# Moving the fourth unit's up products ahead of the first unit's last down product, and one VectorE split ahead of the gate factors

## Chip, core and metric

One Trainium2 (trn2) chip, one core of it. The metric is the device time of one execution in microseconds (us). The kernel before takes 157.17 us, the median of 3 runs (157.0 to 157.17 us).

## What is computed

`x` is 8 batches of 128 tokens with 128 values each, all float32. A mixture of eight routed experts and one shared expert is added to it:

```python
g = einsum('bsd,edf->ebsf', h, Wg);  u = einsum('bsd,edf->ebsf', h, Wu)   
expert_output = einsum('be,ebsd->bsd', gating_probs, einsum('ebsf,efd->ebsd', silu(g) * u, Wd))
shared = (silu(h @ Sg) * (h @ Su)) @ Sd
out = x + (1 - sg) * expert_output + sg * shared                             # sg: one number per batch
```

## The kernel before

**Splits.** Each float32 operand is split into a rounded part ("hi", rounded to the matmul's own type) and the rest ("lo" = value minus hi). A product is then three matmuls: hi by hi, hi by lo and lo by hi. Each is 128x128 weights against 512 columns.

**Units.** The tokens lie in two halves of 512 columns, and F = 512 is cut into four slices of 128. One expert is thus 8 units (`UNITS`), unit k having slice f = k % 4 and half h = k // 4. The shared expert goes first (lines 543 to 609), then the eight routed ones (`routed_expert`, L611). A unit passes these stations:

- PE (TensorE): gate product, three matmuls into `g_ps` (L578, L580, L583), then up product, three matmuls into `u_ps` (L591, L592, L594). For the shared expert's first two units these are lines 549 to 568.
- ACT (ScalarE): `silu_of`, silu of the gate (L340).
- DVE (VectorE): `hidden`, silu times up, into `h_ps` (L431).
- ACT: `hidden_hi`, the rounded part `h_hi` (L345).
- DVE: `hidden_lo`, the lower part `h_lo` (L436).
- PE: `down`, three matmuls into `y_ps`. The first two (L519, L521) want `h_hi` and the last (L524) wants `h_lo`.

`down` runs `LAG` = 2 units behind gate and up: for k = 2 to 7 the shared expert's loop (L600 to L609) issues gate k, up k, down k - 2. The gates of units 2 and 3 are taken ahead of the loop (L598, L599). `g_ps`, `u_ps`, `silu` and `h_ps` have two buffers each, so up k waits until `hidden` of unit k - 2 is done (L589). "The first unit" in the title is unit 0, the third unit 2, the fourth unit 3.

**Order.** Five engines run programs written out by hand, each strictly in its written order, with semaphores between them. PE starts a matmul's weight load (PEld in the trace) while the matmul in front still runs. A wait in `down` stands in front of the weight load of the matmul that it guards.

- DVE, shared expert (L456 to L471): hidden 0, hidden 1, a transpose of the second half of the tokens (L460), lo 0, lo 1, hidden 2, hidden 3, `factors()`, lo 2, lo 3, hidden 4, then hidden k and lo k - 1 in turn for k = 5 to 7.
- `factors()` (L445) makes the routed experts' coefficients from two small loads: `not_sg` = 1 - sg, a `tensor_scalar` of 128x8 (L447), then `coef` = gates times `not_sg`, a `tensor_tensor` of 128x64 (L451).
- POOL (GpSimd) waits for `coef` (L273) ahead of `xs`, the tokens scaled by the coefficients (L246), two instructions. Before that it has the second half's `x_lo` (L241) and the lower part of the first routed weight slice (L251).
- ACT, shared expert (L366 to L380): silu 0 and 1, h_hi 0 and 1, x_hi of the second half (L327), silu 2 and 3, w_hi slice 0 (L335), h_hi 2 and 3, w_hi slice 1, silu 4, xs_hi of the first half (L331, waits for POOL's `xs`), h_hi 4, silu 5, w_hi slice 2, h_hi 5, silu 6, xs_hi of the second half, h_hi 6, silu 7, w_hi slice 3, h_hi 7.
- SP (SyncE) issues the loads. None of its steps is touched.

Of the kernel before, what the change touches and what calls it, by code (L numbers as in the profile page):

```python
# [13 lines left out]
LAG = 2  # L14
# [4 lines left out]
GATE, UP, DOWN = range(3)  # L19
# [8 lines left out]
def build(nc, x, gates, shared_gate, Wg, Wu, Wd, Sg, Su, Sd, out):  # L28
# [3 lines left out]
    NF = F // P  # L32
    UNITS = NF * HALVES
# [18 lines left out]
    with ctx:  # L52
        def sbuf(name, shape, dtype):
            return ctx.enter_context(nc.sbuf_tensor(name, shape, dtype))

        def sem(name):
            return ctx.enter_context(nc.semaphore(name))
# [13 lines left out]
        w_hi = [sbuf(f"w_hi{i}", [P, 3, NF, P], FP32R) for i in range(2)]  # L71
# [47 lines left out]
        x_t_done = sem("x_t_done")  # L119
        x1_turned = sem("x1_turned")  # L120
        first_act_hi = sem("first_act_hi")
        first_dve_hi = sem("first_dve_hi")
        first_dve_lo = sem("first_dve_lo")
        first_pool_lo = sem("first_pool_lo")
# [31 lines left out]
        def f32(t):  # L156
            return t.bitcast(FP32)
# [242 lines left out]
        def vector_program(dve):  # L400
# [24 lines left out]
            def hidden(n, k, first=False, to=None):  # L425
                dve.wait_ge(silu_done, n + 1)
                dve.wait_ge(up_done, n + 1)
                if not first:

                    dve.wait_ge(h_lo_done, n - BANKS + 1)  # L430
                dve.tensor_tensor((to or h_ps[k % BANKS])[:, :], silu[k % BANKS][:, :], u_ps[k % BANKS][:, :],  # L431
                                  ALU.mult).then_inc(hidden_done, 1)

            def hidden_lo(n, k):
                dve.wait_ge(h_hi_done, n + 1)
                dve.tensor_tensor(h_lo[k % HB][:, :], h_ps[k % BANKS][:, :], f32(h_hi[k % HB][:, :]),  # L436
                                  ALU.subtract).then_inc(h_lo_done, 1)
# [7 lines left out]
            def factors():  # L445
                dve.wait_ge(sg_loaded, DMA)
                dve.tensor_scalar(not_sg[:, :], coef[:, E, :], -1.0, 1.0, ALU.mult, ALU.add)\  # L447
                   .then_inc(one_minus, 1)
                dve.wait_ge(gates_loaded, DMA)
                dve.wait_ge(one_minus, 1)  # L450
                dve.tensor_tensor(coef[:, 0:E, :].rearrange("p e b -> p b e"), gates_sb[:, :, :],  # L451
                                  not_sg[:, :].unsqueeze(2).to_broadcast([P, B, E]), ALU.mult)\
                   .then_inc(coef_ready, 1)
# [8 lines left out]
            hidden_lo(1, 1)  # L462
            hidden(2, 2)
            hidden(3, 3)
            factors()
            hidden_lo(2, 2)
            hidden_lo(3, 3)
            hidden(4, 4)
            for k in range(5, UNITS):
# [35 lines left out]
        def tensor_program(pe):  # L505
# [6 lines left out]
            warm(HALF_N)  # L512
            pe.wait_ge(ident_built, 1)

            def down(n, k, buf, begin=False):
                f, h = k % NF, k // NF
                hi, lo = w_hi[buf][:, DOWN, f, :], w_lo[buf][:, DOWN, f, :]
                pe.wait_ge(h_hi_done, n + 1)
                pe.matmul(y_ps[h][:, :], lo, h_hi[k % HB][:, :], start=begin, stop=False,  # L519
                          skip_group_check=True)  # L520
                pe.matmul(y_ps[h][:, :], hi, h_hi[k % HB][:, :], start=False, stop=False,  # L521
                          skip_group_check=True)
                pe.wait_ge(h_lo_done, n + 1)
                pe.matmul(y_ps[h][:, :], hi, h_lo[k % HB][:, :], start=False,  # L524
                          stop=f == NF - 1, skip_group_check=True)\
                  .then_inc(down_done, 1)

            def transpose_piece(i):
                n, m = PIECES[i]
                for q in range(n, m):  # L530
                    last = pe.transpose(first_ps[i][:, (q - n) * P:(q - n + 1) * P], x_nat[:, q, :], ident[:, :])
                last.then_inc(x_transposed, 1)
# [38 lines left out]
            def first_gate(k):  # L571
                f, h = k % NF, k // NF
                g = g_ps[k % BANKS]
                if k == NF:
                    pe.wait_ge(x_hi_done[2], 1)
                pe.wait_ge(silu_done, k - BANKS + 1)
                pe.wait_ge(first_act_hi, 1)
                pe.matmul(g[:, :], w_hi[0][:, GATE, f, :], x_hi[:, h, :], start=True, stop=False)  # L578
                pe.wait_ge(first_pool_lo, 1)
                pe.matmul(g[:, :], w_lo[0][:, GATE, f, :], x_hi[:, h, :], start=False, stop=False)  # L580
                if k == NF:
                    pe.wait_ge(second_x_lo, 1)
                pe.matmul(g[:, :], w_hi[0][:, GATE, f, :], x_lo[:, h, :], start=False, stop=True)\  # L583
                  .then_inc(gate_done, 1)

            def first_up(k):
                f, h = k % NF, k // NF
                u = u_ps[k % BANKS]
                pe.wait_ge(hidden_done, k - BANKS + 1)  # L589
                pe.wait_ge(first_dve_hi, 1)  # L590
                pe.matmul(u[:, :], w_hi[0][:, UP, f, :], x_hi[:, h, :], start=True, stop=False)  # L591
                pe.matmul(u[:, :], w_hi[0][:, UP, f, :], x_lo[:, h, :], start=False, stop=False)  # L592
                pe.wait_ge(first_pool_lo, 3)
                pe.matmul(u[:, :], w_lo[0][:, UP, f, :], x_hi[:, h, :], start=False, stop=True)\  # L594
                  .then_inc(up_done, 1)
# [1 line left out]

            first_gate(LAG)  # L598
            first_gate(LAG + 1)  # L599
            for k in range(LAG, UNITS):  # L600
                if k > LAG + 1:
                    first_gate(k)
                first_up(k)
                pe.wait_ge(first_dve_hi, 2)
                pe.wait_ge(first_pool_lo, 4 if k == LAG else 5)
                if k == LAG:

                    pe.wait_ge(x_t_done, 1)
                down(k - LAG, k - LAG, 0, begin=(k - LAG) % NF == 0)  # L609

            def routed_expert(base, buf, halves_before, slices_before, first=False):  # L611
                for k in range(UNITS):
                    f, h = k % NF, k // NF
                    g, u = g_ps[k % BANKS], u_ps[k % BANKS]
                    if h == 0:
                        pe.wait_ge(w_lo_done, slices_before + f + 1)
                    if f == 0:
                        pe.wait_ge(xs_lo_done, halves_before + h + 1)
                    pe.wait_ge(silu_done, base + k - BANKS + 1)
                    hi, lo = w_hi[buf][:, GATE, f, :], w_lo[buf][:, GATE, f, :]  # L620
                    pe.matmul(g[:, :], hi, x_hi[:, h, :], start=True, stop=False)  # L621
                    pe.matmul(g[:, :], hi, x_lo[:, h, :], start=False, stop=False)  # L622
                    pe.matmul(g[:, :], lo, x_hi[:, h, :], start=False, stop=True).then_inc(gate_done, 1)  # L623
                    pe.wait_ge(hidden_done, base + k - BANKS + 1)
                    hi, lo = w_hi[buf][:, UP, f, :], w_lo[buf][:, UP, f, :]
                    pe.matmul(u[:, :], hi, xs_hi[buf][:, h, :], start=True, stop=False)  # L626
                    pe.matmul(u[:, :], hi, xs_lo[buf][:, h, :], start=False, stop=False)  # L627
                    pe.matmul(u[:, :], lo, xs_hi[buf][:, h, :], start=False, stop=True)\  # L628
                      .then_inc(up_done, 1)
                    begin = first and k >= LAG and (k - LAG) % NF == 0  # L630
                    if begin:

                        pe.wait_ge(base_scaled, (k - LAG) // NF + 1)
                    down(base + k - LAG, (k - LAG) % UNITS, buf if k >= LAG else 1 - buf, begin=begin)

            routed_expert(UNITS, 1, 0, 0, first=True)
            with pe.Fori(0, MID) as i:
                for q in range(2):
                    routed_expert(2 * UNITS * i + UNITS * (q + 2), q,
                                  2 * HALVES * i + HALVES * (q + 1), 2 * NF * i + NF * (q + 1))  # L640
            routed_expert(E * UNITS, 0, HALVES * (E - 1), NF * (E - 1))
            down(LAST - 1, UNITS - 2, 0)


# [25 lines left out]
        gpsimd_program(nc.gpsimd)  # L670
        scalar_program(nc.scalar)
        vector_program(nc.vector)
        tensor_program(nc.tensor)


# [23 lines left out]
```

## Time and profile before

| | us |
|---|---|
| median of 3 runs | 157.17 |
| lowest, highest run | 157.0, 157.17 |
| the profiled execution's own time | 156.97 |
| its span, first to last instruction | 155.7 |

| engine | busy us | share of span | instructions |
|---|---|---|---|
| PE | 152.5 | 98% | 673 |
| PEld | 124.3 | 80% | 673 |
| ACT | 109.3 | 70% | 204 |
| DVE | 99.0 | 64% | 160 |
| POOL | 77.4 | 50% | 78 |

The granted TensorE clock is 1.000, full speed, over the whole span. Busy time of PE is counted from starts to modelled ends of matmuls that overlap, so a gap between two matmul starts can hide inside "busy". Starts are therefore read, not busy shares. In a timeline a row gives start, duration, engine, line, operation, out<-in and how many instructions are merged (x2: two back to back); in brackets stands the idle time before it and what ended it.

### The profile page before, as it was taken

To read this page: it belongs to the slowest core of one execution; us is meant where nothing else is said; L and a number is where in the kernel's file an instruction comes from. 1 tells how busy PE (TensorE), PEld (TensorE's weight loads), DVE (VectorE), ACT (ScalarE), POOL (GpSimd) and SP (SyncE) were. 2 spreads that over 40 slices of the span, in tenths; PEclk is the share of its full clock that TensorE was granted. 3 is DMA by queue.
4 is the path that set the end of the run, shared out by engine and by line. 5 is a ranking of instruction groups with operands and counts; after the bars stand their busy time and mean duration, and the time that the engine had idled before them with its cause. 6 is when DMAs were issued, how large, how long until landed. Compare 5 with 4: busy or idle time off the path is not lost.

```text
span 155.7 us, 2310 instructions
## 1 busy us (share of the span) xinstructions
PE 152.5 (98%) x673; PEld 124.3 (80%) x673; DVE 99.0 (64%) x160; ACT 109.3 (70%) x204; POOL 77.4 (50%) x78
## 2 busy tenths in 40 slices
PE   7999999999999999999999999999999999999993
PEld 3877888888888888888888888888888888888873
DVE  0698667765666666666666666666665666666692
ACT  4878866777677757775888677766777687755541
POOL 1758982547355555547354825572547355660000
PEclk9999999999999999999999999999999999999999
DMA  4965015003200340015000600060000000000006
GB/s 150 247 164 190 0 47 159 0 2 143 62 0 0 87 121 0 0 33 170 0 0 0 202 0 0 0 202 0 0 0 0 0 0 0 0 0 4 0 0 135
DMA packets 12726, 8.24 MB, mean 53 GB/s; under 512 B 5040, under 2 KB 10672, under 8 KB 12720
## 3 DMA queue, kind: packets, MB, share of 16 engines
q1 hardware_dynamic: 12144, 7.64, 17.2%
q10 hardware_dynamic: 576, 0.52, 1.0%
q8 instruction: 3, 0.05, 0.2%
q14 instruction: 3, 0.02, 0.0%
HBM read 7.64 MB, written 0.52 MB: 52 GB/s over the span
## 4 chain that ended last, share of the span: by engine, by line
PE 98%; ACT 0%; issue 0%
PE y_ps L524 11%; PE y_ps L521 10%; PE y_ps L519 10%; PE u_ps L627 9%; PE g_ps L622 9%; PE u_ps L628 9%; PE g_ps L623 9%; PE u_ps L626 9%; PE g_ps L621 9%; PE u_ps L507 2%; PE u_ps L594 1%; PE u_ps L592 1%; PE u_ps L591 1%; PE g_ps L583 1%; PE g_ps L580 1%; PE g_ps L578 1%
## 5 line engine op out<-in xcount | busy, mean ns | idle before, releaser
L431 DVE TENSOR_TENSOR h_ps<-silu,u_ps 128x512 f32<-128x512 f32 x71 | 49.3, 696 | 49.1 <-PE u_ps L628 45.6
L345 ACT ACTIVATE h_hi<-h_ps 128x512 fp32r<-128x512 f32 x71 | 42.6, 600 | 38.6 <-DVE h_ps L431 38.5
L251 POOL TENSOR_TENSOR w_lo<-w_raw,w_hi 128x384 fp32r<-128x384 f32 x32 | 32.5, 1016 | 38.8 <-ACT w_hi L335 38.7
L436 DVE TENSOR_TENSOR h_lo<-h_ps,h_hi 128x512 fp32r<-128x512 f32 x71 | 48.2, 682 | 0.0
L340 ACT ACTIVATE silu<-g_ps 128x512 f32<-128x512 f32 x72 | 42.8, 597 | 0.2 <-PE g_ps L557 0.2
L256 POOL TENSOR_TENSOR xs_lo<-xs,xs_hi 128x512 fp32r<-128x512 f32 x16 | 20.7, 1291 | 15.8 <-ACT xs_hi L331 15.8
L524 PE MATMUL y_ps<-h_lo,w_hi 128*128 128x512 f32 x71 | 27.8, 392 | 0.0
L519 PE MATMUL y_ps<-h_hi,w_lo 128*128 128x512 f32 x71 | 27.6, 389 | 0.0
L521 PE MATMUL y_ps<-h_hi,w_hi 128*128 128x512 f32 x71 | 27.6, 389 | 0.0
L627 PE MATMUL u_ps<-xs_lo,w_hi 128*128 128x512 f32 x64 | 24.9, 389 | 0.0
L621 PE MATMUL g_ps<-x_hi,w_hi 128*128 128x512 f32 x64 | 24.9, 389 | 0.0
L628 PE MATMUL u_ps<-xs_hi,w_lo 128*128 128x512 f32 x64 | 24.9, 389 | 0.0
L622 PE MATMUL g_ps<-x_lo,w_hi 128*128 128x512 f32 x64 | 24.9, 389 | 0.0
L623 PE MATMUL g_ps<-x_hi,w_lo 128*128 128x512 f32 x64 | 24.9, 389 | 0.0
L626 PE MATMUL u_ps<-xs_hi,w_hi 128*128 128x512 f32 x64 | 24.9, 389 | 0.0
L246 POOL TENSOR_TENSOR xs<-x_t,coef 128x512 f32<-128x512 f32 x16 | 16.3, 1041 | 0.5 <-DVE coef L451 0.5
L335 ACT ACTIVATE w_hi<-w_raw 128x384 fp32r<-128x384 f32 x32 | 16.6, 518 | 0.0
L524 PEld LDWEIGHTS y_ps<-h_lo,w_hi 128*128 128x128 f32 x71 | 13.3, 188 | 3.3 <-DVE h_lo L436 0.6
L519 PEld LDWEIGHTS y_ps<-h_hi,w_lo 128*128 128x128 f32 x71 | 13.3, 188 | 2.8
L521 PEld LDWEIGHTS y_ps<-h_hi,w_hi 128*128 128x128 f32 x71 | 13.3, 188 | 2.8
L621 PEld LDWEIGHTS g_ps<-x_hi,w_hi 128*128 128x128 f32 x64 | 12.0, 188 | 2.5
L626 PEld LDWEIGHTS u_ps<-xs_hi,w_hi 128*128 128x128 f32 x64 | 12.0, 188 | 2.5
(81 smaller groups left out, 119.4 us busy)
## 6 DMA issues: line engine op xcount, KB each, us to landing
w_raw<-in_L_cond_Wg SPq DMA_DIRECT2D x8, 256.0 KB, 2.7
w_raw<-in_L_cond_Wu SPq DMA_DIRECT2D x8, 256.0 KB, 3.2
w_raw<-in_L_cond_Wd SPq DMA_DIRECT2D x8, 256.0 KB, 3.8
w_raw<-in_L_cond_Sg ACTq DMA_DIRECT2D x2, 128.0 KB, 3.0
x_nat<-in_x SPq DMA_DIRECT2D x2, 128.0 KB, 2.8
w_raw<-in_L_cond_Sd SPq DMA_DIRECT2D x1, 256.0 KB, 4.0
x_blk<-in_x SPq DMA_DIRECT2D x4, 64.0 KB, 3.1
out<-y_blk SPq DMA_DIRECT2D x4, 64.0 KB, 2.2
```

Of the source, the lines that this page charges most:

```text
L340: act.activation(silu[k % BANKS][:, :], g_ps[k % BANKS][:, :], ACT.Silu)\
L345: act.activation(h_hi[k % HB][:, :], h_ps[k % BANKS][:, :], ACT.Copy)\
L431: dve.tensor_tensor((to or h_ps[k % BANKS])[:, :], silu[k % BANKS][:, :], u_ps[k % BANKS][:, :], ALU.mult).then_inc(hidden_done, 1)
L436: dve.tensor_tensor(h_lo[k % HB][:, :], h_ps[k % BANKS][:, :], f32(h_hi[k % HB][:, :]), ALU.subtract).then_inc(h_lo_done, 1)
L519: pe.matmul(y_ps[h][:, :], lo, h_hi[k % HB][:, :], start=begin, stop=False, skip_group_check=True)
L521: pe.matmul(y_ps[h][:, :], hi, h_hi[k % HB][:, :], start=False, stop=False, skip_group_check=True)
L524: pe.matmul(y_ps[h][:, :], hi, h_lo[k % HB][:, :], start=False, stop=f == NF - 1, skip_group_check=True)\
L621: pe.matmul(g[:, :], hi, x_hi[:, h, :], start=True, stop=False)
L622: pe.matmul(g[:, :], hi, x_lo[:, h, :], start=False, stop=False)
L623: pe.matmul(g[:, :], lo, x_hi[:, h, :], start=False, stop=True).then_inc(gate_done, 1)
L626: pe.matmul(u[:, :], hi, xs_hi[buf][:, h, :], start=True, stop=False)
L627: pe.matmul(u[:, :], hi, xs_lo[buf][:, h, :], start=False, stop=False)
```

## The change

Two edits. In the PE program, `down` is cut into `down_rounded` (its first two matmuls, with the wait on `h_hi`) and `down_lower` (the wait on `h_lo` and the last matmul). Unit 0's lower down product goes behind unit 3's up products; all later units keep their order. In the DVE program, lo 2 goes ahead of `factors()`. No instruction is added or removed.

```diff
@@ DVE program, shared expert
             hidden(2, 2)
             hidden(3, 3)
+            hidden_lo(2, 2)
             factors()
-            hidden_lo(2, 2)
             hidden_lo(3, 3)
             hidden(4, 4)
@@ PE program
-            def down(n, k, buf, begin=False):
+            def down_rounded(n, k, buf, begin=False):
                 f, h = k % NF, k // NF
                 hi, lo = w_hi[buf][:, DOWN, f, :], w_lo[buf][:, DOWN, f, :]
                 pe.wait_ge(h_hi_done, n + 1)
...
+            def down_lower(n, k, buf):
+                f, h = k % NF, k // NF
+                hi = w_hi[buf][:, DOWN, f, :]
                 pe.wait_ge(h_lo_done, n + 1)
                 pe.matmul(y_ps[h][:, :], hi, h_lo[k % HB][:, :], start=False,
                           stop=f == NF - 1, skip_group_check=True)\
                   .then_inc(down_done, 1)
+
+            def down(n, k, buf, begin=False):
+                down_rounded(n, k, buf, begin)
+                down_lower(n, k, buf)
@@ PE program, shared expert from unit 2 on
             first_gate(LAG)
             first_gate(LAG + 1)
-            for k in range(LAG, UNITS):
-                if k > LAG + 1:
-                    first_gate(k)
+            first_up(LAG)
+            pe.wait_ge(first_dve_hi, 2)
+            pe.wait_ge(first_pool_lo, 4)
+
+            pe.wait_ge(x_t_done, 1)
+            down_rounded(0, 0, 0, begin=True)
+
+            first_up(LAG + 1)
+            down_lower(0, 0, 0)
+            pe.wait_ge(first_pool_lo, 5)
+            down(1, 1, 0)
+            for k in range(LAG + 2, UNITS):
+                first_gate(k)
                 first_up(k)
-                pe.wait_ge(first_dve_hi, 2)
-                pe.wait_ge(first_pool_lo, 4 if k == LAG else 5)
-                if k == LAG:
-
-                    pe.wait_ge(x_t_done, 1)
                 down(k - LAG, k - LAG, 0, begin=(k - LAG) % NF == 0)
```

## Rows read from the trace of the kernel before

**Rows 1.** The page: the chain that ended last, shares of the span by engine.

```profile
PE 98%; ACT 0%; issue 0%
```

**Rows 2.** List of waits: waiter <- releaser: us in total, times, longest us.

```profile
PEld y_ps L524 <- DVE h_lo L436: 0.6, 2, 0.4
```

**Rows 3.** Timeline, PE and its weight loads around unit 0's last down product.

```profile
10.14 0.39 PE L521 MATMUL y_ps<-h_hi,w_hi 128*128 128x512 f32 x1
10.48 0.19 PEld L524 LDWEIGHTS y_ps<-h_lo,w_hi 128*128 128x128 f32 x1 [0.38 <-DVE h_lo L436]
10.82 0.40 PE L591 MATMUL u_ps<-x_hi,w_hi 128*128 128x512 f32 x1
12.20 0.39 PE L578 MATMUL g_ps<-x_hi,w_hi 128*128 128x512 f32 x1
```

**Rows 4.** Timeline, the same around unit 2's last down product.

```profile
13.79 0.39 PE L521 MATMUL y_ps<-h_hi,w_hi 128*128 128x512 f32 x1
14.01 0.19 PEld L524 LDWEIGHTS y_ps<-h_lo,w_hi 128*128 128x128 f32 x1 [0.25 <-DVE h_lo L436]
14.35 0.39 PE L578 MATMUL g_ps<-x_hi,w_hi 128*128 128x512 f32 x1
```

**Rows 5.** Timeline, PE: starts at both ends of an undisturbed stretch.

```profile
15.96 0.39 PE L521 MATMUL y_ps<-h_hi,w_hi 128*128 128x512 f32 x1
20.50 0.39 PE L621 MATMUL g_ps<-x_hi,w_hi 128*128 128x512 f32 x1
```

**Rows 6.** Timeline, DVE, 11 to 20 us.

```profile
11.04 1.43 DVE L431 TENSOR_TENSOR h_ps<-silu,u_ps 128x512 f32<-128x512 f32 x2
12.38 0.65 DVE L447 TENSOR_SCALAR not_sg<-coef 128x8 f32<-128x8 f32 x1
13.13 0.28 DVE L451 TENSOR_TENSOR coef<-gates_sb,not_sg 128x64 f32<-128x64 f32 x1
13.27 1.28 DVE L436 TENSOR_TENSOR h_lo<-h_ps,h_hi 128x512 fp32r<-128x512 f32 x2
16.91 0.68 DVE L436 TENSOR_TENSOR h_lo<-h_ps,h_hi 128x512 fp32r<-128x512 f32 x1
18.76 0.69 DVE L436 TENSOR_TENSOR h_lo<-h_ps,h_hi 128x512 fp32r<-128x512 f32 x1
```

**Rows 7.** Timeline, ACT, 9 to 16 us.

```profile
9.89 0.63 ACT L327 ACTIVATE x_hi<-x_t 128x512 fp32r<-128x512 f32 x1
10.43 1.07 ACT L340 ACTIVATE silu<-g_ps 128x512 f32<-128x512 f32 x2
11.79 1.31 ACT L345 ACTIVATE h_hi<-h_ps 128x512 fp32r<-128x512 f32 x2
14.56 0.63 ACT L331 ACTIVATE xs_hi<-xs 128x512 fp32r<-128x512 f32 x1 [0.56 <-POOL xs L246]
15.19 0.60 ACT L345 ACTIVATE h_hi<-h_ps 128x512 fp32r<-128x512 f32 x1
15.68 0.59 ACT L340 ACTIVATE silu<-g_ps 128x512 f32<-128x512 f32 x1
```

**Rows 8.** Timeline, POOL, 4 to 16 us.

```profile
4.98 3.88 POOL L228 TENSOR_TENSOR w_lo<-w_raw,w_hi 128x256 fp32r<-128x256 f32 x5 [3.50 <-ACT w_hi L303]
10.60 1.31 POOL L241 TENSOR_TENSOR x_lo<-x_t,x_hi 128x512 fp32r<-128x512 f32 x1 [1.75 <-ACT x_hi L327]
11.98 1.01 POOL L251 TENSOR_TENSOR w_lo<-w_raw,w_hi 128x384 fp32r<-128x384 f32 x1
13.49 2.04 POOL L246 TENSOR_TENSOR xs<-x_t,coef 128x512 f32<-128x512 f32 x2 [0.49 <-DVE coef L451]
```

**Rows 9.** Timeline, DVE: its two casts of one input, both while POOL works.

```profile
5.71 0.28 DVE L402 CAST w_hi<-w_raw 128x256 fp32r<-128x256 f32 x1
6.18 0.69 DVE L402 CAST w_hi<-w_raw 128x512 fp32r<-128x512 f32 x1 [0.19 <-DMA w_raw<-in_L_cond_Sd]
```

**Rows 10.** Timeline, PE: unit 4's last down product.

```profile
18.23 0.39 PE L524 MATMUL y_ps<-h_lo,w_hi 128*128 128x512 f32 x1
```

## The prediction

> **What bounds the kernel now.** I read the page first. The chain of waits that ended last is 98% PE, over a span of 155.7 us [rows 1]. DVE, ACT and POOL are busy for 64%, 70% and 50%, so only what delays a matmul counts. Next the list of waits, for anything that holds PE or its weight loads once real work has begun: one entry is left, the last down product's weights waiting for `h_lo`, twice, 0.6 us together [rows 2]. Then the timeline, by starts of matmuls. Undisturbed, 20 matmuls go by between 15.96 and 20.50 us [rows 5], 0.227 us from start to start. That is the price of one slot. The list of waits has no other entry for PE or its weight loads between the shared expert and the last unit, so behind 15.96 us I take the order as PE's own and see nothing to win. The profiled execution took 156.97 us, 1.27 us more than its span, and lies 0.20 us (0.13%) under the median of 157.17 us. What I gain in the span I take off the median.
>
> **What the two stalls cost.** First stall: from L521 at 10.14 to L591 at 10.82 are two slots, 0.454 us, but 0.68 us went by: 0.226 us lost [rows 3]. The weight load sat 0.38 us idle, but the matmul in front was covering part of that. Second stall: L521 at 13.79 to L578 at 14.35, again two slots: 0.56 less 0.454 is 0.106 us [rows 4]. Behind each stall the spacing is also a little wide: 10.82 to 12.20 took 1.38 us for six slots (1.362), and 14.35 to 15.96 took 1.61 us for seven (1.589) [rows 3 to 5]. That is 0.04 us more. Nothing in the trace names its cause, but it follows both stalls and stands nowhere else, so I count it as going with them. All in all 0.37 us (0.33 without that part), 0.24% (0.21%) of the median. A measurement of this kernel can tell about 0.2% from no change, 0.31 us.
>
> **First edit, PE.** Three matmuls (unit 3's up) move ahead of one; none is added. L591 would start a slot after L521, at 10.37. It waits for hidden 1, which is over before lo 0 and lo 1, so long before 11.04 [rows 6]. The three take 10.37 to 11.05, then unit 0's lower down follows at 11.05, its weights from 10.82. lo 0 released them at 10.48 before [rows 3], so 0.34 us of cover remains. Unit 1's down then runs from 11.28, its last matmul at 11.73 with weights at 11.50. It needs lo 1, which ends by 11.04, where the next DVE row starts [rows 6]. Gain 0.23 us. What comes earlier too: gate 4 starts at 11.96. Its third matmul, two slots on, starts loading weights at 12.19 and needs the second half's `x_lo` from POOL, done at 10.60 + 1.31 = 11.91 [rows 8]. Cover 0.28 us: cost nothing.
>
> By itself this edit would be given back. Unit 2's lower down would be due at 13.79 instead of 14.02, and lo 2 would still release its weights at 14.01, since `factors()` is in front of it. The second stall grows from 0.11 to 0.33 us.
>
> **Second edit, DVE.** It brings lo 2 forward. lo 2 needs `h_hi` of unit 2: ACT starts it at 11.79, so it ends at 12.39 [rows 7], with 0.04 us for the signal 12.43. DVE itself is free at about 12.25, since hidden 3 no longer waits for up 3. lo 2 is done at 12.43 + 0.68 = 13.11; its weights are due at 13.79 - 0.227 = 13.56. Cover 0.45 us. The second stall goes, 0.11 us.
>
> **What becomes late instead.** `factors()` now starts when lo 2 has been under way for 0.60 us (the pitch of such operations, half of 1.28 less overlap [rows 6]), at 13.03 instead of 12.38. Behind it hang, in this order: `coef`, POOL's `xs`, ACT's `xs_hi`, `h_hi` of unit 4 (next in ACT's order), silu 5, hidden 5, lo 4, unit 4's lower down. I follow this chain with x for the duration of `not_sg`. `coef` starts 0.105 after `not_sg` ends (13.13 less 13.025), takes 0.284, and POOL follows 0.08 later [rows 6, 8]: 13.03 + x + 0.47 = 13.50 + x. POOL to `xs_hi` takes 14.56 - 13.49 = 1.07. ACT begins the operation behind a copy of 512 columns after 0.54 (9.89 to 10.43) [rows 7], so `h_hi` 4 starts at 15.11 + x. Before it was 15.19, and all that follows kept fixed distances from it: lo 4 ran from 16.91, 0.68 us, to 17.59 [rows 6]. The matmul follows an end of `h_lo` by 0.06 us to the weights and 0.11 us to its own start (13.27 + 0.68 = 13.95, weights 14.01, next slot 14.35 less 0.227) [rows 4, 6]. So it could start at 17.76 + (x - 0.08) = 17.68 + x. It is due at 18.23 [rows 10] less 0.37 = 17.86. **The chain stalls PE once x is over 0.18 us.** Before, it was 0.5 us away from doing so.
>
> How long is x? `not_sg` took 0.645 us for 8 columns, while `coef`, 64 columns, took 0.284 [rows 6]. The trace says why: POOL's L251 ran from 11.98 to 12.99, and `not_sg`, begun at 12.38, ended at 13.03, just behind it [rows 8]. The other case of this kind is the pair of casts, both with one SBUF input and POOL at work: 256 columns took 0.28 us, 512 columns 0.69 us [rows 9], over twice as much for twice the work, so one of them was held up. Moved to 13.03, `not_sg` meets an idle POOL, which waits for `coef` itself. Bounds: above 0.645 (its own former time), below nearly nothing. Between them I take the nearest row, `coef`'s, as a ceiling of 0.28, and with an eighth of its columns something near 0.17. At 0.17 the chain is just in time; at 0.28 it costs 0.10 us.
>
> The Trainium skill (SBUF — State Buffer, section "Who interferes with whom") states that a `tensor_scalar` in a mode using both ports contends with GpSimd for a shared pair, held for the whole instruction, so that the later one blocks. The trace agrees with it as far as 0.645 us ending 0.04 us behind POOL's instruction can. By that rule the stall of 0.4 us worked out below does not come; without it, it does.
>
> Further down: lo 5 ended at 18.76 + 0.69 = 19.45 [rows 6] and its matmul, nine slots behind 18.23, was due at 20.27; less 0.17 for the signal and weights, and 0.37 for the earlier PE, 0.28 us of cover remain, more than x = 0.28 takes. Routed unit 0 needs `xs_lo` at 20.1: POOL's `xs` ended at 15.53, and two instructions of the size of L251 (1.01) and L241 (1.31) later [rows 8] it is 17.9. The loads and their triggers on SP hang on steps ahead of both edits or on far later ones, and stay. **Sum:** 0.37 - 0.00 = 0.37 us; span 155.33, this execution 156.60, median 156.80 us.
>
> **Rivals.**
>
> *The factors chain gives part back (x about 0.28).* For it: `coef` itself is that long with 64 columns. Unit 4's lower down stalls 0.10 us: gain 0.27, 156.90 us. If the wide spacing stays as well, the gain is 0.23 to 0.33.
>
> *The factors are slow by themselves (x = 0.645), slower than before.* Then the matmul starts at 18.33 instead of 17.86: 0.47 us lost at L524 of unit 4, near 18 us, and 0.02 behind it. Net 0.37 - 0.49 = 0.12 us slower, 157.29 us. It is slower than before from x = 0.53 on, and by over 0.31 us only from x of about 0.84. Against it: the end beside POOL's end. For it: only the bare duration.
>
> *The change does not do what it says.* If `h_hi` 2 or POOL's `x_lo` came later than read (POOL spans are rough), PE would wait somewhere else between 11 and 14 us, and the gain would lie between 0 and 0.2: about 157.05 us. Both have 0.28 us of cover or more.
>
> **Chances.** The forecast (0.33 to 0.37, with little given back) 0.62; partial return 0.20; slow factors 0.12; a new wait 0.06. The forecast lies only 0.06 us beyond the 0.31 us bound, and medians scatter by 0.1, so a good fifth of its chance falls to "same", as do nearly all of the others. Faster by over 0.2%: 0.52; within 0.2%: 0.43; slower by over 0.2%: 0.05. The range goes from 156.60 (all gained, medians 0.2 apart in its favour) to 157.25, nearly up to the slow factors' 157.29.
>
> **What would show it.** Right: the list of waits has no `h_lo` entry for L524; L591 follows L521 by one slot at 10.37; L578 of unit 5 starts at about 14.01; `not_sg` lasts under 0.2 us and starts near 13.0; PE reaches the routed experts' first matmul 0.37 us sooner than 20.50, at 20.13. Wrong: `not_sg` still at 0.6 us; a new wait of L524's weights for `h_lo` near 17.7 to 18.2; or starts from 20 us on that lead by less than 0.2 us.

## The result, and the profile after

The changed kernel takes 156.62 us, the median of 20 runs (156.25 to 157.12 us). The kernel before, run beside it, takes 157.08 us (median of 20). The ratio is 0.9974 with a 95% interval of 0.9962 to 0.9985: faster by 0.26%, 0.41 us of 157.08, where 0.37 us was forecast. The two medians themselves differ by 0.46 us. The whole interval, 0.15 to 0.38%, lies on the faster side, so the kernel is faster; that it is so by over 0.2%, the smallest change that the prediction held measurable, is not shown. The runs of the kernel before go from 156.78 to 157.66 us, with one at 159.01.

| | before | after |
|---|---|---|
| profiled execution, us | 156.97 | 156.72 |
| its span, us | 155.7 | 155.4 |
| unit 0's first down matmul starts (A) | 9.91 | 10.04 |
| first routed matmul starts (B) | 20.50 | 20.25 |
| A to B: 45 slots (undisturbed, 45 times 0.227 is 10.21) | 10.59 | 10.21 |
| A to the end of the span | 145.8 | 145.4 |

The two spans differ by 0.3 us only, since this execution reached A 0.13 us later; nothing ahead of A was edited. A to B leaves that out and is the measure used below. It fell by 0.38 us.

The edits lengthened the code, so lines moved: unit k's lower down product is L528 (was L524), gates L586, L588, L591, ups L599, L600, L602, the routed gate L634.

The timeline of PE and its weight loads in the kernel after, around the places of [rows 3 and 4]:

```profile
10.04 0.39 PE L519 MATMUL y_ps<-h_hi,w_lo 128*128 128x512 f32 x1
10.27 0.39 PE L521 MATMUL y_ps<-h_hi,w_hi 128*128 128x512 f32 x1
10.49 0.39 PE L599 MATMUL u_ps<-x_hi,w_hi 128*128 128x512 f32 x1
...
11.17 0.39 PE L528 MATMUL y_ps<-h_lo,w_hi 128*128 128x512 f32 x1
...
13.66 0.39 PE L521 MATMUL y_ps<-h_hi,w_hi 128*128 128x512 f32 x1
13.89 0.39 PE L528 MATMUL y_ps<-h_lo,w_hi 128*128 128x512 f32 x1
14.12 0.39 PE L586 MATMUL g_ps<-x_hi,w_hi 128*128 128x512 f32 x1
...
20.25 0.39 PE L634 MATMUL g_ps<-x_hi,w_hi 128*128 128x512 f32 x1
```

L521 to L599 is one slot (0.22 us) where L521 to L591 took 0.68 for two [rows 3]. From 13.66 to 14.12 are two slots, 0.46 us, where it took 0.56 [rows 4]. The list of waits of the kernel after has no entry of PE or its weight loads for `h_lo` any more.

DVE and POOL in the kernel after, against [rows 6 and 8]:

```profile
12.55 0.69 DVE L436 TENSOR_TENSOR h_lo<-h_ps,h_hi 128x512 fp32r<-128x512 f32 x1
13.16 0.16 DVE L447 TENSOR_SCALAR not_sg<-coef 128x8 f32<-128x8 f32 x1
13.42 0.28 DVE L451 TENSOR_TENSOR coef<-gates_sb,not_sg 128x64 f32<-128x64 f32 x1
...
17.10 0.68 DVE L436 TENSOR_TENSOR h_lo<-h_ps,h_hi 128x512 fp32r<-128x512 f32 x1
```

```profile
12.11 1.02 POOL L251 TENSOR_TENSOR w_lo<-w_raw,w_hi 128x384 fp32r<-128x384 f32 x1
13.79 2.04 POOL L246 TENSOR_TENSOR xs<-x_t,coef 128x512 f32<-128x512 f32 x2 [0.66 <-DVE coef L451]
```

`not_sg` takes 0.16 us in place of 0.645. It begins at 13.16, just after POOL's L251 has ended at 13.13. `coef` ends at 13.70; measured from A, POOL's `xs` starts 3.75 us on, against 3.58 before (13.49 - 9.91): 0.17 us later.

The weight loads at the end of that chain, unit 4's lower down, in the kernel after:

```profile
17.52 0.19 PEld L521 LDWEIGHTS y_ps<-h_hi,w_hi 128*128 128x128 f32 x1
17.84 0.19 PEld L528 LDWEIGHTS y_ps<-h_lo,w_hi 128*128 128x128 f32 x1
17.97 0.19 PEld L586 LDWEIGHTS g_ps<-x_hi,w_hi 128*128 128x128 f32 x1
```

A weight load follows the one in front by one slot, so L528's was due at 17.75 and came at 17.84, 0.06 us behind the end of lo 4 (17.10 + 0.68). The matmul in front covered the 0.09 us: L586's weights are on time. It can cover little more. Before, the weight loads of the two lower downs started 0.34 us (10.48, due at 10.14) and 0.21 us (14.01, due at 13.80) late, and 0.226 and 0.106 us were lost: 0.11 us was hidden each time. So the chain arrives with about 0.02 us to spare.

### The profile page after: what moved, and what is told of

Its sections match the earlier page's. It is cut to its first block, busy times and chain, and to the rows that moved or that the text cites. A ratio compares the mean times of both kernels' runs of the same rounds, so it can differ in the third digit from the quotient of the medians.

```text
span 155.4 us, 2306 instructions
## 1 busy us (share of the span) xinstructions
PE 152.1 (98%) x673; PEld 123.9 (80%) x673; DVE 98.4 (63%) x160; ACT 108.9 (70%) x204; POOL 77.3 (50%) x78
## 4 chain that ended last, share of the span: by engine, by line
PE 94%; DMA 3%; SPq 1%; ACT 0%; issue 0%
PE y_ps L521 10%; PE y_ps L528 10%; PE y_ps L519 10%; PE u_ps L640 9%; PE g_ps L635 9%; PE g_ps L636 9%; PE u_ps L641 9%; PE u_ps L639 9%; PE g_ps L634 9%; DMA w_raw<-in_L_cond_Su 3%; PE g_ps L586 1%; PE g_ps L588 1%; PE u_ps L600 1%; PE u_ps L599 1%; PE u_ps L602 1%; PE g_ps L591 1%
## 5 line engine op out<-in xcount | busy, mean ns | idle before, releaser
L251 POOL TENSOR_TENSOR w_lo<-w_raw,w_hi 128x384 fp32r<-128x384 f32 x32 | 32.5, 1016 | 38.3 <-ACT w_hi L335 38.2
L528 PE MATMUL y_ps<-h_lo,w_hi 128*128 128x512 f32 x71 | 27.6, 389 | 0.0
L521 PE MATMUL y_ps<-h_hi,w_hi 128*128 128x512 f32 x71 | 27.6, 389 | 0.0
L634 PE MATMUL g_ps<-x_hi,w_hi 128*128 128x512 f32 x64 | 24.9, 389 | 0.0
L528 PEld LDWEIGHTS y_ps<-h_lo,w_hi 128*128 128x128 f32 x71 | 13.3, 188 | 2.8
L521 PEld LDWEIGHTS y_ps<-h_hi,w_hi 128*128 128x128 f32 x71 | 13.3, 188 | 2.8
L634 PEld LDWEIGHTS g_ps<-x_hi,w_hi 128*128 128x128 f32 x64 | 12.0, 188 | 2.5
```

## Experiments

Each is read by A to B of its profile and by its ratio to the kernel before on the same chip. Each A to B comes from one profile.

| kernel | A to B, us | ratio (95% interval) |
|---|---|---|
| before | 10.59 | |
| after | 10.21 | 0.9974 (0.9962 to 0.9985) |
| 1: PE edit alone | 10.63 | 0.9997 (0.9978 to 1.0016) |
| 2: DVE edit alone | 10.46 | 0.9988 (0.9967 to 1.0010) |
| 3: after, factors 0.33 us later | 10.54 | 1.0007 (0.9979 to 1.0034) |
| 4: after, factors 0.6 us later | 10.81 | 1.0017 (0.9998 to 1.0035) |
| 5: before, POOL idle at not_sg | 10.46 | 0.9988 (0.9968 to 1.0009) |
| 6: PE edit, POOL idle at not_sg | 10.20 | 0.9971 (0.9952 to 0.9990) |
| 7: after, again | 10.23 | 0.9971 (0.9953 to 0.9989) |

The ratios of 1 to 5 each include 1.000 and decide little; their verdicts rest on the traces. Those of 6 and 7 exclude it.

### 1. The PE edit alone

The changed kernel with DVE's old order:

```diff
             hidden(3, 3)
-            hidden_lo(2, 2)
             factors()
+            hidden_lo(2, 2)
             hidden_lo(3, 3)
```

> The PE edit alone; factors() stays ahead of lo 2. My theory (lo 2 is what unit 2's lower down waits for, and not_sg is held until POOL's L251 is done): the 0.23 us stall at unit 0's down is gone, the stall at unit 2's lower down grows from 0.11 to 0.33 us, not_sg still lasts about 0.65 us, and the time is that of the kernel before within 0.05 us (ratio 1.000, 0.9995 to 1.0005 by the sum). Rival (the PE edit is the whole gain, the DVE edit is decoration): second stall stays at 0.11 us, ratio 0.9985. By the trace the two differ by 0.22 us in the lead of PE at its first routed matmul over unit 0's first down matmul (10.59 us before, 10.21 in the changed kernel): 10.57 against 10.35.

A to B is 10.63 us. PE and its weight loads in the kernel with the PE edit alone, first the weights, then the matmuls:

```profile
14.27 0.19 PEld L528 LDWEIGHTS y_ps<-h_lo,w_hi 128*128 128x128 f32 x1 [0.51 <-DVE h_lo L436]
```

```profile
13.79 0.39 PE L521 MATMUL y_ps<-h_hi,w_hi 128*128 128x512 f32 x1
...
14.61 0.40 PE L586 MATMUL g_ps<-x_hi,w_hi 128*128 128x512 f32 x1
```

L521 to L586 takes 0.82 us for two slots (0.454): 0.37 us lost where 0.33 was expected, and there is no other gap. The weight load was 0.48 us late (due at 13.79), and again some 0.11 us of that was hidden. The whole gain of 0.23 us at unit 0 is given back at unit 2. DVE and POOL in the same kernel say why:

```profile
12.50 0.78 DVE L447 TENSOR_SCALAR not_sg<-coef 128x8 f32<-128x8 f32 x1
```

```profile
12.24 1.01 POOL L251 TENSOR_TENSOR w_lo<-w_raw,w_hi 128x384 fp32r<-128x384 f32 x1
```

Hidden 3 no longer waits for up 3, so `not_sg` begins earlier, but it lasts until 13.28, just behind POOL's 13.25, as before. What DVE gains in front of `not_sg` it loses in it: counted from A, `not_sg` starts 2.34 us on (before, 2.47) and ends 3.12 us on, as before.

### 2. The DVE edit alone

The kernel before with lo 2 ahead of `factors()`:

```diff
             hidden(3, 3)
+            hidden_lo(2, 2)
             factors()
-            hidden_lo(2, 2)
             hidden_lo(3, 3)
```

> The DVE edit alone; PE keeps its order. My theory: the stall at unit 0's down stays at 0.23 us, the one at unit 2's is gone, not_sg falls from 0.645 to about 0.16 us since POOL is idle when it runs, gain 0.11 to 0.14 us, ratio about 0.9992; from unit 0's first down matmul to the first routed matmul 10.45 to 10.48 us. Rival (the two edits need each other in both directions): no gain, 10.59 us.

10.46 us, at the low end of what was expected. From L521 to L591 it is 10.42 to 11.10, 0.23 us over two slots: the first stall stands unchanged. The second is gone, and `not_sg` takes 0.16 us. So the DVE edit is worth 0.13 us by itself, the PE edit nothing (-0.04) by itself, and both together 0.38.

### 3 and 4. The factors made late again

In the changed kernel, one more DVE operation ahead of `factors()`. It adds a tile of tokens to itself and writes the sum into `h_last`, which the last unit overwrites before it is read, so that the output stays the same. Experiment 4 has 512 for 256.

```diff
             hidden_lo(2, 2)
+            dve.tensor_tensor(h_last[:, 0:256], x_t[:, 0, 0:256], x_t[:, 0, 0:256], ALU.add)
             factors()
```

> The changed kernel with one more DVE operation (128x256, a sum into a tile not yet in use) ahead of factors(), which makes coef and all behind it about 0.33 us later. My theory (the chain coef, xs, xs_hi, h_hi 4, silu 5, hidden 5, lo 4 ends at unit 4's lower down, with no more than 0.05 us of cover in the changed kernel): a new stall of about 0.3 us there, near 18 us, and nowhere else; ratio to before about 0.9995 to 1.000. Rival (the chain has cover, PE alone sets the time): no stall, ratio 0.9974 as the changed kernel.

> The same with 128x512, coef about 0.60 us later. My theory: a stall of about 0.57 us at unit 4's lower down; slower than before by 0.2 us, ratio 1.001; this is the rival of the slow factors made real. Rival (cover in the chain): 0.9974. If the slope is right, this kernel is 0.27 us behind the one with 256 columns.

A to B is 10.54 and 10.81 us: 0.33 and 0.60 us over the changed kernel, 0.27 apart. Lo 4 starts 0.34 and 0.60 us later from A than in the changed kernel (7.40 and 7.66 us against 7.06), so the delay did reach the end of the chain. The only gap from A to B is at unit 4's lower down (L529 here). The weight loads of the kernel with 256 columns, then of that with 512:

```profile
17.09 0.19 PEld L522 LDWEIGHTS y_ps<-h_hi,w_hi 128*128 128x128 f32 x1
17.75 0.19 PEld L529 LDWEIGHTS y_ps<-h_lo,w_hi 128*128 128x128 f32 x1 [0.47 <-DVE h_lo L436]
```

```profile
17.84 0.19 PEld L522 LDWEIGHTS y_ps<-h_hi,w_hi 128*128 128x128 f32 x1
18.75 0.19 PEld L529 LDWEIGHTS y_ps<-h_lo,w_hi 128*128 128x128 f32 x1 [0.72 <-DVE h_lo L436]
```

Matmul to matmul, from L522 past L529, it is 17.31 to 18.08 and 18.07 to 19.09, 0.32 and 0.57 us over two slots. Delay goes into the time one for one. Cover is the delay that a chain can take before PE stalls: by the gaps it is 0.01 to 0.03 us in the changed kernel, next to nothing. This new stall gives back nearly all of the two removed ones with 0.33 us of delay; with 0.6 us PE is 0.22 us later at B than in the kernel before. By time, the interval of experiment 4 (0.9998 to 1.0035) leans that way without excluding no change, and experiment 3 is undecided.

### 5. What holds not_sg: POOL

PE and DVE as before; POOL's first routed slice goes behind `xs`, so that POOL idles while `not_sg` runs:

```diff
-            slice_lo(0, 1, 0)
             pool.wait_ge(coef_ready, 1)
...
                 scale(1, h)
+            slice_lo(0, 1, 0)
             slice_lo(1, 1, 0)
```

> The kernel before with POOL's lower part of the first routed weight slice (L251) moved behind xs, so that POOL waits idle while not_sg runs; PE and DVE as before. If not_sg's 0.645 us is a wait for POOL's instruction: not_sg lasts 0.16 us where it stands, lo 2 comes about 0.4 us earlier, the stall at unit 2's lower down goes, the one at unit 0's stays, and from unit 0's first down to the first routed matmul it is 10.46 us as with the DVE edit alone. If not_sg was slow because of its place just behind a product (hidden 3) or because of the coefficients' load: it stays at 0.6 us, the second stall stays, 10.59 us.

DVE in the kernel before with POOL idle:

```profile
12.53 0.17 DVE L447 TENSOR_SCALAR not_sg<-coef 128x8 f32<-128x8 f32 x1
12.80 0.28 DVE L451 TENSOR_TENSOR coef<-gates_sb,not_sg 128x64 f32<-128x64 f32 x1
12.94 1.28 DVE L436 TENSOR_TENSOR h_lo<-h_ps,h_hi 128x512 fp32r<-128x512 f32 x2
```

The same instruction at the same place in DVE's order, behind the same product, takes 0.17 us where it took 0.645. Only POOL's order differs, so neither its place behind hidden 3 nor the load of the coefficients made it slow. The second stall is gone and the first stands, 10.46 us, as with the DVE edit alone. So the wait for POOL, 0.48 us, is what made lo 2 late in the kernel before: counted from A, lo 2 starts at 2.88 us here and at 3.36 us there.

The Trainium skill (SBUF — State Buffer, section "Who interferes with whom") names a mechanism: a `tensor_scalar` can run in a mode that uses both ports, and then blocks behind a GpSimd instruction for the shared pair. All nine profiles of this case agree with it: 0.645 and 0.78 us with an end within 0.04 us of POOL's (before, experiment 1), 0.16 or 0.17 us with POOL idle (the other seven). That the ports are what is waited for, no run here separates; the runs show the wait for POOL's instruction.

### 6. The PE edit with POOL out of the way

The PE edit of the change, DVE's old order, and the POOL move of experiment 5.

> The PE edit alone (as in the first experiment, 10.63 us) with the same POOL move in place of the DVE edit. Lock theory: not_sg 0.16 us, factors() over some 0.5 us earlier than there, so that lo 2 is done 0.1 us around the time when its weights are due: stall of 0 to 0.15 us, 10.21 to 10.36 us, ratio 0.997 to 0.9985; and coef is 0.5 us or more earlier than in the changed kernel, so unit 4's lower down has cover. If factors() then waits for the load of the gates instead, the stall is at the upper end. Rival: not_sg unchanged, 10.63 us.

10.20 us, no gap from A to B: at the lower end of what was expected (10.21), level with the changed kernel. DVE and the weight loads of unit 2 and unit 4 in this kernel:

```profile
12.44 0.17 DVE L447 TENSOR_SCALAR not_sg<-coef 128x8 f32<-128x8 f32 x1
12.71 0.28 DVE L451 TENSOR_TENSOR coef<-gates_sb,not_sg 128x64 f32<-128x64 f32 x1
12.85 1.28 DVE L436 TENSOR_TENSOR h_lo<-h_ps,h_hi 128x512 fp32r<-128x512 f32 x2
...
16.54 0.69 DVE L436 TENSOR_TENSOR h_lo<-h_ps,h_hi 128x512 fp32r<-128x512 f32 x1
```

```profile
13.73 0.19 PEld L528 LDWEIGHTS y_ps<-h_lo,w_hi 128*128 128x128 f32 x1
...
17.82 0.19 PEld L528 LDWEIGHTS y_ps<-h_lo,w_hi 128*128 128x128 f32 x1
```

lo 2 ends at 12.85 + 0.68 = 13.53; 0.06 us for the signal leaves 0.14 us before its weights start. lo 4 ends at 17.23, 0.53 us before the weights where the changed kernel's are 0.09 us late. The DVE edit can be replaced by a POOL edit that costs nothing from A to B and keeps cover at unit 4. It is no faster: 156.53 us beside 156.56 for the changed kernel on the same chip.

### 7. The changed kernel again

> The changed kernel once more, for a second profile: not_sg 0.16 us, no gap between matmul starts over 0.25 us from unit 0's first down on, 10.21 us from there to the first routed matmul, ratio 0.9974 within 0.001. The start of unit 0's first down may differ by some 0.3 us, as it did between profiles so far (9.61 to 10.36 us), since the first loads land at different times; if so it is that, and not the edits, which spreads the runs.

10.23 us, no gap over 0.25 us, ratio 0.9971: as expected within 0.02 us. A came at 10.39 us. The two profiles of one kernel differ by 0.4 us in span (155.4 and 155.8) and by 0.35 us in A, so here the spread lies ahead of A. Unit 4's lower down again came at the limit; PE there:

```profile
18.09 0.39 PE L521 MATMUL y_ps<-h_hi,w_hi 128*128 128x512 f32 x1
18.32 0.40 PE L528 MATMUL y_ps<-h_lo,w_hi 128*128 128x512 f32 x1
18.56 0.39 PE L586 MATMUL g_ps<-x_hi,w_hi 128*128 128x512 f32 x1
```

L528 to L586 is 0.24 us for one slot: 0.01 to 0.02 us lost there.

## Why the prediction was right

The forecast was 156.80 us, a gain of 0.37 us; measured were 156.62 us and, by the ratio, 0.41 us. Of the 0.18 us between the two times, 0.09 us is the kernel before, whose median was 157.08 us and not 157.17; the rest is within the scatter of medians (those of the kernel before lie between 157.03 and 157.17 us). The stretch that the edits touch gained 0.38 us. The forecast held step by step:

- **The two stalls.** 0.226 and 0.106 us were read off; both are gone, and A to B fell by 0.38 us. Experiments 1 and 2 leave one or the other in place.
- **The wide spacing behind a stall (0.04 us)** was counted on a coincidence. It did go with the stalls, and new stalls brought some of it back: A to B exceeds the undisturbed 10.21 by 0.42, 0.33 and 0.60 us in experiments 1, 3 and 4, the gaps themselves being 0.37, 0.32 and 0.57. That is 0.01 to 0.05 us each time. Its cause stays open, and a little of it (18.20 to 18.89 us for three slots, 0.69 us) stood in the changed kernel without a stall.
- **"By itself this edit would be given back."** Shown by experiment 1; the second stall grew to 0.37 us, the forecast said 0.33. The step missed 0.04 us, about half of it because the wide spacing behind the first stall was gone too, so that L521 came 0.25 us earlier from A (3.63 us on, 3.88 before) and not 0.23.
- **x, the duration of not_sg.** 0.17 was taken between bounds of nearly nothing and above 0.645; it is 0.16. This was the term on which the sign hung. That it would fall well below 0.645 was read from the end beside POOL's. That it would fall below the 0.18 at which the chain stalls PE was a choice between bounds, right by 0.02 us, and so partly luck: the nearest row, 0.28, would have cost 0.10 us. The rival with 0.645 is put at 0.47 us lost; the "stall of 0.4 us" that the prediction names in passing is the same stall, loosely rounded.
- **The chain's threshold of 0.18.** The working gave 17.84 us for the start of unit 4's lower down with x at 0.16. It came at 17.97 in an execution that ran 0.13 us later from A on, which is 17.84. Unit 4's weights came 0.09 us late, covered by the matmul in front; 0.33 and 0.60 us more delay gave 0.33 and 0.60 us more time. Threshold and slope are right.
- **The pair of casts** [rows 9]. "One of them was held up" is right. The cast of 512 columns takes 0.43 us in the changed kernel and in experiment 6, and 0.94, 0.60 and 0.94 us in experiments 1, 4 and 5. In those three it starts at 6.72, 7.04 and 7.02 us, POOL's run of L228 ends at 7.38, 7.36 and 7.68, and each time the cast ends 0.28 us behind that. In experiment 6, where the cast started first (6.67), the POOL instruction begun at 6.76 took 0.93 us, where others of its shape take 0.74.
- **Rival "partial return"** (0.27 us, 156.90): not the case, there is no gap. **Rival "slow factors"** (0.12 us slower): its premise is false, since experiment 5 shows that 0.645 is not the instruction's own time; its price fits, since for 0.48 us of lateness it charged 0.12 us over the kernel before, and experiment 4, with 0.60 us by other means, gave 0.22 us at B. **Rival "a new wait between 11 and 14 us"**: no such wait.

The chance of 0.52 for over 0.2% reflected that 0.37 lies close to the bound of 0.31. The measured interval leaves that question open.

## What to carry to other kernels

When the engine that bounds the time shows only small stalls, count the starts of its instructions against its undisturbed spacing, and for each stall removed follow the waiting chain to the next due time: here one edit alone only moved its gain to the next stall. An instruction whose duration is out of proportion to its size, and which ends just behind another engine's, may be waiting inside that duration, where no list of waits shows it. Moving either of the two tests it; here moving one or the other was worth the same (10.46 us alone, 10.21 and 10.20 with the PE edit). Where a chain is moved back to clear a stall, measure how much cover it has left, since delay beyond that comes back one for one.

## What the runs showed of the hardware

- VectorE's 128x8 `tensor_scalar` takes 0.16 to 0.17 us with GpSimd idle (seven profiles), and 0.645 and 0.78 us when begun while a GpSimd `tensor_tensor` with SBUF inputs ran (before, experiment 1); it then ends 0.03 to 0.04 us behind that instruction. I had expected its direction, not that it alone decided the second stall.
- A VectorE cast of 128x512 from SBUF to SBUF, 0.43 us at its shortest, ended 0.28 us behind the end of GpSimd's run in three profiles, whether it had started 0.66 or 0.32 us before that end.
- A weight load that waits costs less than its lateness: in this stream of matmuls 0.11 to 0.12 us of it was hidden by the matmul in front, at both stalls before and at those of experiments 1, 3 and 4.
- Two profiles of one kernel differed by 0.35 us in when unit 0's first down matmul starts, and all nine of this case by 0.78 us (9.61 to 10.39), while A to B of the changed kernel repeated within 0.02 us. Medians over 10 to 20 runs told 0.4 us from nothing, and did not tell 0.1 to 0.2.
